# First attention layer in groups of four sequences, and a retrieval with sums and marks on another engine

### What does this kernel compute?

```python
# first part: one head of width 128
x = x + L0_attn(layernorm(x))       # qkv = z @ W_qkv + b_qkv; softmax(q k^T / sqrt(128)) v; @ W_out + b_out
# last part: product-key retrieval, heads h = 8, nk = 32 keys a side, TOPK = 8
sim = jnp.einsum('pbnhd,hkpd->bpnhk', q, keys)
sx, sy = top_k(sim, 8)                                   # for either side
all_scores = sx[..., :, None] + sy[..., None, :]         # 8 x 8 sums
scores, pk = top_k(all_scores, 8)
o = gelu(x @ key_in[idx]) * softmax(scores)              # the 8 experts chosen, of 1024
x = x + sum(o * key_out[idx])
```

### What does the change do?

The first layer gets a function of its own. It takes the sequences in four groups of four, with one hand-over for each step of a group; the bias of v is added when ScalarE copies the attention's output, and the bias of the output is added to x by GpSimd. The transposition of the output falls away, as the values' product already gives it turned. A group passes through three steps of a pipeline (normalize and project; scores and softmax; values and output).

In the retrieval the 64 sums and the marking (`is_ge`) go from VectorE to GpSimd; the sums stand in GpSimd's order after both halves of the last sequence's marks, and the remainder of the next sequence stands between the halves. VectorE's maxima, index searches and replacements are split over pairs 0 to 7; the largest sums move from pair 1 to pair 2, the searches from pairs 5 and 6 to pairs 6 and 7, and the counting from pair 3 to pair 6.

```diff
-def attention(nc, layer, qsrc, kvsrc, res, dest, w, consts, heads, dim, lens=None, scale=1.0, causal=False,
...
+def single_attention(nc, layer, x, w, consts, scale):
+    G = 4
+    N = NB // G
+        stats, mv = m.sb("stats", [P, 2, G, 6]), m.sb("mv", [P, 2, G, 2])
+        rstd = m.sb("rstd", [P, 2, G])
+        normal, zs, qT, kT, v, pr, prT, oT = (m.sb(n, [P, 2, G, P]) for n in (
+            "normal", "zs", "qT", "kT", "v", "pr", "prT", "oT"))
+        mx, rz = m.sb("mx", [P, 2, G]), m.sb("rz", [P, 2, G])
+        Z, Q, K, V, S, T, O, Y = (m.ps(n) for n in ("Z", "Q", "K", "V", "S", "T", "O", "Y"))
...
+        steps = range(-1, N + 2)
...
+        @block.tensor
+        def _(pe):
+            for s in steps:
+                if has(s - 1):
+                    n = s - 1
+                    pe.wait_ge(q_ready, n + 1)
+                    pe.wait_ge(k_ready, n + 1)
...
+                    for g in range(G):
+                        last = nc.tensor.matmul(S[:, part(g)], qT[:, n % 2, g, :], kT[:, n % 2, g, :], start=True, stop=True)
+                    last.then_inc(s_full, 1)
+                if has(s):
+                    n = s
+                    pe.wait_ge(normal_ready, G * (n + 1))
...
+                    for g in range(G):
+                        last = nc.tensor.transpose(Z[:, part(g)], normal[:, n % 2, g, :], consts["ident"][:, :])
+                    last.then_inc(z_full, 1)
+                if has(s - 2):
+                    n = s - 2
+                    pe.wait_ge(weight_ready, n + 1)
...
+                    for g in range(G):
+                        last = nc.tensor.transpose(T[:, part(g)], pr[:, n % 2, g, :], consts["ident"][:, :])
+                    last.then_inc(t_full, 1)
+                if has(s):
+                    n = s
+                    pe.wait_ge(zs_ready, n + 1)
...
+                    nc.tensor.matmul(Q[:, :], w["q"], flat(zs, n), start=True, stop=True).then_inc(q_full, 1)
...
+                    nc.tensor.matmul(K[:, :], w["k"], flat(zs, n), start=True, stop=True).then_inc(k_full, 1)
+                if has(s - 2):
+                    n = s - 2
+                    pe.wait_ge(prT_ready, n + 1)
+                    pe.wait_ge(v_ready, n + 1)
...
+                    for g in range(G):
+                        last = nc.tensor.matmul(O[:, part(g)], v[:, n % 2, g, :], prT[:, n % 2, g, :], start=True, stop=True)
+                    last.then_inc(o_full, 1)
+                if has(s):
+                    n = s
...
+                    for g in range(G):
+                        last = nc.tensor.matmul(V[:, part(g)], zs[:, n % 2, g, :], w["v"], start=True, stop=True)
+                    last.then_inc(v_full, 1)
+                if has(s - 2):
+                    n = s - 2
+                    pe.wait_ge(oT_ready, n + 1)
...
+                    for g in range(G):
+                        last = nc.tensor.matmul(Y[:, part(g)], oT[:, n % 2, g, :], w["o"], start=True, stop=True)
+                    last.then_inc(y_full, 1)
...
+        @block.vector
+        def _(dve):
+            def statistics(n):
+                r = n % 2
+                for g in range(G):
+                    nc.vector.bn_stats(stats[:, r, g, :], x[:, G * n + g, :]).then_inc(stats_ready, 1)
+                wait(dve, normal_ready, G * (n - 1))
+                for g in range(G):
+                    dve.wait_ge(stats_ready, G * n + g + 1)
+                    nc.vector.bn_aggr(mv[:, r, g, :], stats[:, r, g, :]).then_inc(mv_ready, 1)
+                dve.wait_ge(mv_ready, G * (n + 1))
+                nc.vector.tensor_scalar(rstd[:, r, :], mv[:, r, :, 1], LN_EPS, None, ALU.add).then_inc(spread_ready, 1)
+            statistics(0)
...
+                if has(s - 1):
+                    n = s - 1
+                    pool.wait_ge(rz_ready, n + 1)
+                    nc.gpsimd.tensor_tensor(pr[:, n % 2, :, :], pr[:, n % 2, :, :],
+                                            rz[:, n % 2, :].unsqueeze(2).to_broadcast([P, G, P]), ALU.mult
+                                            ).then_inc(weight_ready, 1)
+                if has(s + 2):
+                    root(s + 2)
+                if has(s):
+                    n = s
+                    pool.wait_ge(normal_ready, G * (n + 1))
+                    nc.gpsimd.tensor_tensor(x[:, G * n:G * n + G, :], x[:, G * n:G * n + G, :],
+                                            w["bo_all"].unsqueeze(1).to_broadcast([P, G, P]), ALU.add).then_inc(shifted, 1)
...
         turns = range(-1, NB + 4)
+        sides = best[:, :, :].rearrange("p (h s) k -> p h s k", s=2)
         @block.gpsimd
         def _(pool):
             pool.wait_ge(preset, 3)
-            for b in range(-1, NB):
-                if has(b):
-                    pool.wait_ge(middle_ready, b + 1)
-                    nc.gpsimd.tensor_tensor(thirds[:, b % 4, 2, :, :], rest[:, :, :], thirds[:, b % 4, 1, :, :],
-                                            ALU.subtract).then_inc(low_ready, 1)
-                for side in (1, 0) if has(b) else ():
+            def remainder(n):
+                pool.wait_ge(high_ready, n + 1)
+                wait(pool, low_ready, n)
+                nc.gpsimd.tensor_tensor(rest[:, :, :], simsT[:, n % 2, :, :], thirds[:, n % 4, 0, :, :],
+                                        ALU.subtract).then_inc(rest_ready, 1)
+            remainder(0)
+            for b in range(NB):
+                pool.wait_ge(best_ready, b + 1)
+                nc.gpsimd.tensor_tensor(sums[:, :, :, :],
+                                        sides[:, :, 0, :].unsqueeze(3).to_broadcast([P, heads, K, K]),
+                                        sides[:, :, 1, :].unsqueeze(2).to_broadcast([P, heads, K, K]),
+                                        ALU.add).then_inc(sums_ready, 1)
+                pool.wait_ge(middle_ready, b + 1)
+                nc.gpsimd.tensor_tensor(thirds[:, b % 4, 2, :, :], rest[:, :, :], thirds[:, b % 4, 1, :, :],
+                                        ALU.subtract).then_inc(low_ready, 1)
+                pool.wait_ge(replaced, b + 1)
+                nc.gpsimd.tensor_scalar(chosen[:, :, :, :], chosen[:, :, :, :], 3e38, None, ALU.is_ge
+                                        ).then_inc(marked, 1)
+                for side in (1, 0):
                     if side:
...
                         nc.gpsimd.tensor_tensor(spots[:, g, :, :], spots[:, g, :, :],
                                                 value[:, g, :].unsqueeze(1).to_broadcast([P, nk, K]),
                                                 ALU.mult).then_inc(spotted, 1)
-                if has(b + 1):
-                    pool.wait_ge(high_ready, b + 2)
-                    wait(pool, low_ready, b + 1)
-                    nc.gpsimd.tensor_tensor(rest[:, :, :], simsT[:, (b + 1) % 2, :, :], thirds[:, (b + 1) % 4, 0, :, :],
-                                            ALU.subtract).then_inc(rest_ready, 1)
+                    if side and has(b + 1):
+                        remainder(b + 1)
...
-            sides = best[:, :, :].rearrange("p (h s) k -> p h s k", s=2)
+            def greatest(n, some):
+                if some.start == 0:
+                    dve.wait_ge(sims_ready, n + 1)
+                    wait(dve, sums_ready, n)
+                for g in some:
+                    last = v.max(best[:, g, :], sims[:, n % 2, g, :])
+                if some.stop == G:
+                    last.then_inc(best_ready, 1)
+            def indices(n, some):
+                if some.start == 0:
+                    dve.wait_ge(best_ready, n + 1)
+                for g in some:
+                    last = v.max_index(index[:, g, :], best[:, g, :], sims[:, n % 2, g, :])
+                if some.stop == G:
+                    link(last)
+                    link(v.tensor_copy(indexb[:, :, :], index[:, :, :]))
+            def replace(n, some):
+                for h in some:
+                    last = v.match_replace(chosen[:, h, :, :].rearrange("p a b -> p (a b)"), gbest[:, n % 2, h, :],
+                                           sums[:, h, :, :].rearrange("p a b -> p (a b)"), 3e38)
+                if some.stop == heads:
+                    last.then_inc(replaced, 1)
             for t in turns:
                 b = t - 2
                 for p in range(PAIR):
...
                         if has(b - 1):
                             weigh(b - 1, 1)
                         if has(t):
-                            dve.wait_ge(sims_ready, t + 1)
-                            for g in range(G):
-                                last = v.max(best[:, g, :], sims[:, t % 2, g, :])
-                            link(last)
-                            link(v.tensor_tensor(sums[:, :, :, :],
-                                                 sides[:, :, 0, :].unsqueeze(3).to_broadcast([P, heads, K, K]),
-                                                 sides[:, :, 1, :].unsqueeze(2).to_broadcast([P, heads, K, K]), ALU.add))
```

(195 more changed lines are left out.)

438 lines of the change are left out of this document (2 added, 436 removed).

### What did one profiled run look like?

One profiled execution on the slowest core, in us unless ns is written; L12 is line 12 of the kernel. 1 busy time (PEld: TensorE's weight loads), 2 busy tenths in 40 slices (PEclk: granted clock), 3 DMA queues, 4 the chain that ended last, 5 costly groups with the idle time before them and its releaser, 6 DMA issues. The chain is left out here.

```text
span 3075.4 us, 61111 instructions
## 1 busy us (share of the span) xinstructions
PE 2682.5 (87%) x22444; PEld 1926.5 (63%) x22444; DVE 2051.9 (67%) x5136; ACT 1195.4 (39%) x2402; POOL 1156.8 (38%) x1401
## 2 busy tenths in 40 slices
PE   7599597989998979999999698788988588799998
PEld 6377365557886746666788576533888466455555
DVE  3288465247775646565677697399967566599996
ACT  3234132315553432222566365300700133566664
POOL 1277563004443400000455355166500643355552
PEclk9899698899999989999999799899999689799999
DMA  1100000000002033333100100020087010000000
GB/s 63 41 2 2 30 2 2 0 5 1 1 1 87 3 79 101 97 100 99 40 2 2 67 7 5 9 55 0 1 221 222 0 40 2 1 1 2 1 2 15
DMA packets 47907, 108.50 MB, mean 35 GB/s; under 512 B 5632, under 2 KB 10256, under 8 KB 46096
## 3 DMA queue, kind: packets, MB, share of 16 engines
q1 hardware_dynamic: 47632, 104.80, 11.5%
HBM read 99.00 MB, written 5.78 MB: 34 GB/s over the span
## 5 line engine op out<-in xcount | busy, mean ns | idle before, releaser
L3388 POOL TENSOR_TENSOR L3f_spots<-L3f_spots,L3f_value 128x256 bf16<-128x256 bf16 x256 | 168.7, 694 | 155.8 <-DVE L3f_spots L3559 155.8
L3506 ACT ACTIVATE L3f_expd<-L3f_A,L3f_offset 128x512 f32<-128x512 f32 x256 | 161.9, 683 | 86.8 <-PE L3f_A L3414 86.6
L3578 DVE SCALAR_TENSOR_TENSOR L3f_gated<-L3f_B,L3f_expd 128x512 f32<-128x512 f32 x256 | 164.5, 684 | 35.1 <-ACT L3f_expd L3506 25.3
L2446 DVE TENSOR_TENSOR L1f_h<-L1f_gate,L1f_up_ps 128x512 f32<-128x512 f32 x132 | 90.7, 687 | 135.6 <-ACT L1f_gate L2351 115.9
L2319 PEld LDWEIGHTS L1f_y<-weights,L1f_h 128*128 128x128 f32 x1056 | 138.2, 193 | 63.2 <-issue 56.2
L2351 ACT ACTIVATE L1f_gate<-L1f_gate_ps 128x512 f32<-128x512 f32 x132 | 78.8, 597 | 242.9 <-PE L1f_gate_ps L2305 242.7
L2319 PE MATMUL L1f_y<-weights,L1f_h 128*128 128x128 f32 x1056 | 139.0, 277 | 4.3 <-DVE L1f_h L2457 4.3
L3434 PE MATMUL L3f_W<-ident,L3f_gated 128*128 128x128 f32 x1024 | 141.6, 282 | 0.9 <-DVE L3f_gated L3578 0.9
L2305 PE MATMUL L1f_gate_ps<-zT,weights 128*128 128x512 f32 x264 | 137.5, 603 | 0.0
L2307 PE MATMUL L1f_up_ps<-zT,weights 128*128 128x512 f32 x264 | 136.6, 599 | 0.0
L2946 PE MATMUL L2f_values_up<-weights,L2f_values_src 128*128 128x512 f32 x256 | 126.3, 619 | 9.4 <-DVE L2f_values_weighed L2961 9.4
(11 more groups left out here) (667 smaller groups left out, 7183.9 us busy)
## 6 DMA issues: line engine op xcount, KB each, us to landing
L1f_share<-shares SPq DMA_DIRECT2D x128, 256.0 KB, 3.5
L2f_out_share<-head_shares SPq DMA_DIRECT2D x128, 256.0 KB, 6.8
weights<-in_w_L_ffn SPq DMA_DIRECT2D x1, 6432.0 KB, 17.6
weights<-in_w_L_ffn SPq DMA_DIRECT2D x1, 4644.0 KB, 14.1
head_shares<-L2f_values_turnedw SPq DMA_DIRECT2D x16, 256.0 KB, 5.1
weights<-in_w_L_ffn SPq DMA_DIRECT2D x1, 2837.0 KB, 9.5
weights<-in_w_L_attn SPq DMA_DIRECT2D x1, 2180.5 KB, 8.0
weights<-in_w_L_attn SPq DMA_DIRECT2D x1, 2112.0 KB, 8.1
```

The source lines that it names most:

```text
L2446: v.tensor_tensor(h[:, n % RING, :], gate[:, n % SRING, :], Up[n % 2][:, :], ALU.mult).then_inc(product_ready, 1)
L3388: nc.gpsimd.tensor_tensor(spots[:, g, :, :], spots[:, g, :, :], value[:, g, :].unsqueeze(1).to_broadcast([P, nk, K]), ALU.mult).then_inc(s ...
L3506: nc.scalar.activation(expd[:, p % 2, i, :], A[:, i, :], ACT.Exp, bias=offset[:, b % 2, h:h + 1]).then_inc(exp_ready, 1)
L3578: v.scalar_tensor_tensor(gated[:, p % 2, i, :], B[:, i, :], K + 0.5, expd[:, p % 2, i, :], ALU.is_gt, ALU.mult).then_inc(gated_ready, 1)
```

### How fast was the old version?

| what | value |
|---|---|
| time, median of 3 (lowest to highest) | 3081.79 us (3078.48 to 3083.65) |
| profiled execution: time, span | 3077.18 us, 3075.4 us |
| first layer, 20 to 40 us: TensorE, VectorE, ScalarE, GpSimd busy | 19.50, 7.01, 7.69, 2.99 us of 20; granted clock 1.00 |
| retrieval, 2800.0 to 2824.3 us: TensorE, VectorE, ScalarE, GpSimd busy | 22.58, 22.74, 15.55, 12.58 us of 24.3; granted clock 1.00 |
| a turn of the retrieval | 24.4 us (190 masked halves, 16 a turn, in 290 us) |
| TensorE in the retrieval, float32 | four products of 128 columns in a row 1.05 us; eight transpositions 1.09; one product of 512 columns 1.03 |
| VectorE's steps in a turn | sums 0.80 us, marking 0.43, counting 0.67, value copy 0.19, one index search 0.16 |
| GpSimd, one elementwise float32 step of 128 x 512 | 1.04 us |

### Did it help?

The edit saved 1.6% of the run time.

| | before, on the same chip | after |
|---|---|---|
| time, median of 4 | 3081.09 us (3078.48 to 3083.65) | 3029.32 us (3026.76 to 3036.82) |
| ratio, 95% interval | | 0.9836 [0.9816, 0.9856] |
| profiled execution: time, span | 3077.18, 3075.4 us | 3026.76, 3024.6 us |
| first layer, first to last instruction | 97.7 us | 40.2 us |
| retrieval, from the start of the normalization ahead of it to the start of its last addition to x | 464.8 us | 473.3 us |

The account below looks back on a forecast made before the run. TensorE was taken to bound the first layer, and a ring between GpSimd and VectorE the changed retrieval's turn. Sum: 3082 - 51 (first layer) + 15 (retrieval) = 3046 us, range 3024 to 3066.

Parts of the forecast that it names:

- 47 us for the layer, 51 saved: First layer: taking four sequences at once shortens it from 97.7 us to 47 us, 51 us saved.
- 30 us of products for sixteen sequences: First layer, TensorE: products and transpositions take 7.4 us for four sequences, 30 us for sixteen.
- 16 us for the statistics and the first and last steps: First layer: statistics before the first product, and first and last steps with nothing to overlap, add some 16 us.
- The way to slower that the forecast named: First layer's gaps halve the granted clock, products take 60 us, retrieval's turn grows to 27 us, engines wait: 3095 us.
- The ring: Retrieval: VectorE's 12.1 us, GpSimd's marks 10.61, remainder 1.16, sums 1.04 and four hand-overs: 25.2 us, 0.8 above today's turn.
- would shorten the turn: Retrieval: VectorE, busy 22.7 of a turn's 24.4 us, loses 0.80 and 0.43 us, which alone would shorten the turn.
- TensorE's waits for the late marks: Retrieval: TensorE waiting for late marks raises the cost from 11 us over 14 full turns to 15 us.
- 15 were forecast: Retrieval as a whole: 11 us over 14 full turns, with TensorE's waits 15 us slower.

### Why the forecast held in the time and how its steps fared

**The main cause.** The kernel is faster (0.9836 [0.9816, 0.9856]) because of the first attention layer. With that part alone the kernel took 3020.76 us, 0.9821 [0.9799, 0.9842] of the kernel before; with the retrieval's part alone 3094.59 us, 1.0048 [1.0032, 1.0064].

**First layer: right in kind, gain too small.** The forecast was 47 us for the layer, 51 saved; it took 40.2 us, 57.5 saved. It counted 30 us of products for sixteen sequences, and TensorE was busy 31.05 us. The term that was mis-sized is what stands around them: 16 us for the statistics and the first and last steps, where 40.2 - 31.05 = 9.2 us were measured. The forecast added those steps as if TensorE idled in them; in fact statistics cost 3.7 us ahead of the first product, and the last two steps idled 10.44 - 6.79 = 3.7 us. The way to slower that the forecast named, gaps that drop the granted clock, does not show: the granted clock reads 1.00 in every stretch of the layer.

**Retrieval: right that it gets slower, but for another reason.** The forecast was a ring: GpSimd's marks, the remainder, the second marks and the sums, then VectorE from the largest sums to the first search, 25.2 us against a turn of 24.4. The turn became 25.53 us, from 24.57. That the two figures lie so close is luck. The ring exists, but its work in the changed kernel is 24.3 us, the turn less 1.19 us that VectorE waits for ScalarE and TensorE inside it. With the remainder moved out of the ring the kernel took 3031.18 us, with the sums back on VectorE 3032.52 us, and in both the turn stayed at 25.5 us, with no wait for GpSimd's sums left. So the step that failed is that VectorE's lower load "would shorten the turn" if there were no ring: it took a turn as a sum of busy time. A turn here is a sum of stretches of two pairs, each the larger of what VectorE and what TensorE's chain need there. In pairs 0, 2 and 4 TensorE has an extra job of about 2 us (1.95, 2.15 and 1.91), and VectorE's heavy steps stood beside these. The change evened VectorE's work out. That shortened pairs 0-1 by 0.66 and pairs 4-5 by 0.60 us, down to TensorE's chain, and lengthened pairs 6-7, where TensorE has no extra, from 4.36 to 6.56 us: 2.20 - 1.26 = 0.94 us a turn lost. The 2.20, to within 0.04, are the first search (1.13), the counting and value copy (0.82), six maxima (0.57) and 0.33 by which the second search got slower, less 0.61 that VectorE had waited before. With the six maxima, the counting and the value copy moved out of pairs 6 and 7 and the sums back on VectorE the turn was 24.56 us, against 25.53 with the sums back alone; with the same moves and the sums left on GpSimd it was 25.47 us, and VectorE waited 2.60 us a turn for them. Those moves put the counting ahead of the first search, and with it 0.9 us into the ring. So the pairs are shown to set the turn of the changed kernel, and the ring to set it once the pairs are relieved in this way.

**A term that did not appear.** 4 us were added for TensorE's waits for the late marks. In the turn read here the second marks end at 2753.19 and TensorE starts on them at 2754.64, right behind its own turning: no wait. The thirteen turns from the third to the sixteenth start of the largest sums took 331.1 instead of 321.2 us, 9.9 more; the whole retrieval took 8.5 more in the profiled executions, where 15 were forecast. With the retrieval's part alone the time rose by 15 us (3079.57 to 3094.59), but of these its trace has only 9.1 in the retrieval, and 5.7 in the paired experts of the third block, which the change does not touch.

**The sum.** 3046 us were forecast, 3029 measured. The first layer's 6.5 and the retrieval's 6.5 us go the same way and make up 13 of the 17. All that lies between the two parts took 2496.2 us before and 2494.6 after in the profiled executions, another 1.6; what is left is less than the spread of the executions (3026.76 to 3036.82 us).

### To carry to other kernels

Do not even out an engine's work over the steps of a loop before looking at what the other engine has in each step: a loop bound by two engines in turn costs the sum of the larger ones, and heavy steps of both belong in the same place. When work is moved to an idle engine that handles its jobs in order, add up the ring that it closes (here 11.3 us of marks and remainder ahead of a 1.07 us sum). Before a ring is called the limit, take off the waits for others that lie inside it (here 1.19 of 25.53 us): a ring with such waits has room. And when a limit is removed by moving work, look where that work has gone: here it lengthened the ring, and the time did not move until both were opened.

### What did the runs show of the hardware?

A short VectorE instruction with two operands in SBUF can be stopped by a GpSimd instruction for all that instruction's length. In the run with the sums back on VectorE and its maxima, counting and value copy moved out of pairs 6 and 7 (timeline of both engines):

```profile
2745.55 1.16 POOL L2923 TENSOR_TENSOR L3f_rest<-L3f_simsT,L3f_thirds 128x512 f32<-128x512 f32 x1
2745.71 1.54 DVE L3160 TENSOR_TENSOR L3f_sums<-L3f_best 128x512 f32<-128x512 f32 x1
...
2751.68 1.17 POOL L2929 TENSOR_TENSOR L3f_thirds<-L3f_rest,L3f_thirds 128x512 bf16<-128x512 f32 x1
2751.73 1.15 DVE L3182 SCALAR_TENSOR_TENSOR L3f_offset<-L3f_gbest,L3f_logz 128x8 f32<-128x8 f32 x1
```

A step of 8 elements a partition took 1.15 us (the median of this run too), where it took 0.17 us in the kernel before: it started 0.05 us behind GpSimd and ended with it. The sums took 1.54 us instead of 0.80. VectorE went through pairs 0 and 1 of this run without a wait, in 6.92 us; less these 0.74 us it would be 6.18 us (an estimate), close to the 6.13 us of TensorE's chain in the change. The short step stands in pair 2, and its stretch took 6.33 us. The Trainium skill, page "SBUF — State Buffer", section "SBUF: two separate sides", says of the port pair that VectorE and GpSimd share that it is "an exclusive lock, not a bandwidth split", held for the whole instruction; the trace agrees in the short step (0.17 to 1.15 us), while the sums lost 0.74 us in the 1.00 us that they ran beside GpSimd's step.

At the start of the first layer a pair of 512-column products took 2.07 us, and 1.12 us from the second group on, though the granted clock reads 1.00, the 2.4 GHz level, in both stretches. No run here shows the reason. It cost about 2.6 us: the products for queries, keys and values took 5.48 us from the first start to the last end in the first group, and 2.87 us in the second.
